# A causal attention and mixture-of-experts block: two products of a chunk's maximum and one scaling of the row sums change places in their engines' queues

### What does this kernel compute?

```python
x = x + attn(layernorm(x))        # x [4, 4096, 2048], 16 heads of 128, causal softmax
x = x + ffn(layernorm(x))         # top 2 of 8 experts (M = 512) and a shared expert (1024)
# attn: softmax(q k^T / sqrt(128), causal) @ v, then the output projection
```

### Which lines change?

The function `maxima_pe` takes over the two products of a chunk's maximum, unchanged, and is called after the slot's projection pieces instead of ahead of them. The two waits of the row sums' product name a chunk one slot further back, and `sums_before` takes in the slot's own sum. ScalarE's scaling of acc moves from before the second exponential of a chunk to before its last one (position KC - 1); in a unit's last chunk it stays before the second.

```diff
@@ slot_pe
+        if not opens_chunk(s - LAV):
+            values_pe(E, s - LAV)
+        b = s - LAV - 3
+        if b in unit_no:
+            n = unit_no[b]
+            E.wait_ge(*sum_bf.at(n))
+
+            if last_max(s, 3) is not None:
+                E.wait_ge(*mx_nb.at(last_max(s, 3)))
+            if last_max(s, 2) is not None:
+                E.wait_ge(*mx_dve.at(("b", last_max(s, 2))))
+            E.matmul(bank6[:], ones_bf[:], accb[:], start=True, stop=True).then_inc(*sum_pe.tick(n))
+
+    def maxima_pe(E, s):
         if s - 1 in chunk_no:
             n = chunk_no[s - 1]
             E.wait_ge(*mx_dve.at(("a", n)))
...
             E.matmul(bank6[:, 128:129], ones1[:], mgb[:], start=True,
                      stop=True).then_inc(*mx_pe.tick(("b", n)))
-        if not opens_chunk(s - LAV):
-            values_pe(E, s - LAV)
-        b = s - LAV - 3
-        if b in unit_no:
-            n = unit_no[b]
-            E.wait_ge(*sum_bf.at(n))
-
-            if last_max(s, 2) is not None:
-                E.wait_ge(*mx_nb.at(last_max(s, 2)))
-            if last_max(s, 1) is not None:
-                E.wait_ge(*mx_dve.at(("b", last_max(s, 1))))
-            E.matmul(bank6[:], ones_bf[:], accb[:], start=True, stop=True).then_inc(*sum_pe.tick(n))
@@ sums_before
-        done = [n for n, b in enumerate(unit_end) if b + LAV + 3 < s]
+        done = [n for n, b in enumerate(unit_end) if b + LAV + 3 <= s]
@@ slot_act
-        if 0 <= e < nB and blocks[e][3] % KC == 1 and blocks[e][3] > KC:
+        if (0 <= e < nB and blocks[e][3] > KC
+                and blocks[e][3] % KC == (1 if chunks[chunk_of[e]][5] else KC - 1)):
             n = chunk_of[e]
             E.wait_ge(*mx_al.at(n))
@@ attn_tensor
             slot_pe(E, s)
             for piece in per_slot.get(s, ()):
                 proj_pe(E, piece)
+            maxima_pe(E, s)
             if opens_chunk(s - LAV):
                 values_pe(E, s - LAV)
```

### Where does the old version spend its time?

One profiled execution on the slowest core, in us unless ns is written; L12 is line 12 of the kernel. 1 busy time (PEld: TensorE's weight loads), 2 busy tenths in 40 slices (PEclk: granted clock), 3 DMA queues, 4 the chain that ended last, 5 costly groups with the idle time before them and its releaser, 6 DMA issues.

```text
span 3683.4 us, 63419 instructions; the slowest of 8 cores (3239.2 to 3683.4 us)
## 1 busy us (share of the span) xinstructions
PE 2970.0 (81%) x14545; PEld 1303.0 (35%) x14545; DVE 1881.3 (51%) x5584; ACT 1659.4 (45%) x2843; POOL 1735.6 (47%) x1667
## 2 busy tenths in 40 slices
PE   3687888878878888888888887855899789888798
PEld 2333333333333333333333333321344344333343
DVE  5646566556556565565555665655344222222245
ACT  3446565556565565555655555654012222222100
POOL 0026666666666666666766666666011322222111
PEclk9799999999999999999999999965899899999899
DMA  5510322222222222223233342050866599998596
GB/s 180 176 48 10 50 40 37 44 40 43 43 39 43 44 33 44 40 42 43 41 41 44 36 44 31 8 95 25 204 140 144 188 325 315 314 320 275 173 352 248
DMA packets 89262, 405.12 MB, mean 110 GB/s; under 512 B 12192, under 2 KB 33840, under 8 KB 63808
## 3 DMA queue, kind: packets, MB, share of 16 engines
q0 software_dynamic: 45408, 255.08, 29.9%
q1 hardware_dynamic: 43488, 145.88, 12.2%
HBM read 430.85 MB, written 135.88 MB: 154 GB/s over the span
## 4 chain that ended last, share of the span: by engine, by line
PE 40%; POOL 26%; issue 13%; ACT 8%; DMA 5%; DVE 4%; another core or an unknown queue 2%; ACTq 1%; POOLq 1%; DVEq 0%; SPq 0%
POOL acc L775 13%; PE bank L531 12%; POOL acc L771 6%; POOL acc L780 6%; ACT pp L747 6%; PE bank L1019 5%; PE bank L1143 5%; PE bank L1030 4%; DMA xr<-hn_s,xids 3%; PE bank L1489 3%; PE bank L625 3%; PE bank L576 2%; PE bank L1624 2%; DVE sc L650 2%
## 5 line engine op out<-in xcount | busy, mean ns | idle before, releaser
L650 DVE TENSOR_SCALAR_CACHE_REDUCE sc<-bank 128x512 f32<-128x512 f32 (+1 forms) x1344 | 887.8, 661 | 866.7 <-PE bank L576 434.5
L531 PE MATMUL bank<-xnt,wsl 128*128 128x512 bf16 x4864 | 1295.5, 393 | 10.8 <-ACT xnt L446 10.7
L747 ACT ACTIVATE pp<-sc,nb 128x512 bf16<-128x512 f32 (+1 forms) x1344 | 885.5, 686 | 15.6 <-DVE nb L679 10.0
L775 POOL TENSOR_TENSOR acc<-acc,pp 128x512 f32<-128x512 f32 (+3 forms) x768 | 818.6, 1066 | 152.1 <-ACT acc L738 44.5
L625 PE MATMUL bank<-pp,v 128*128 128x512 bf16 (+1 forms) x1344 | 525.1, 391 | 219.4 <-ACT pp L747 205.2
L531 PEld LDWEIGHTS bank<-xnt,wsl 128*128 128x128 bf16 x4864 | 459.6, 100 | 518.6 <-issue 86.0
L771 POOL TENSOR_TENSOR acc<-pp 128x512 f32<-128x512 bf16 x288 | 332.1, 1153 | 609.6 <-ACT pp L747 385.7
L738 ACT ACTIVATE acc<-acc,al 128x512 f32<-128x512 f32 x288 | 207.8, 721 | 706.3 <-POOL acc L780 647.3
L576 PE MATMUL bank<-q,k 128*128 128x512 bf16 (+1 forms) x1344 | 521.1, 388 | 0.0
L780 POOL TENSOR_TENSOR acc<-acc,acc 128x512 f32<-128x512 f32 x240 | 303.9, 1266 | 51.0 <-POOL acc L775 50.8
L625 PEld LDWEIGHTS bank<-pp,v 128*128 128x128 bf16 x1344 | 134.4, 100 | 366.7 <-issue 278.5
(11 more groups left out here) (162 smaller groups left out, 3156.3 us busy)
## 6 DMA issues: line engine op xcount, KB each, us to landing
xt<-x_seq SPq DMA_DIRECT2D x44, 1024.0 KB
yb_s<-yst SPq DMA_DIRECT2D x38, 1024.0 KB
wsl<-wqkv_t POOLq DMA_DIRECT2D x48, 512.0 KB, 6.1
wgc<-wg POOLq DMA_DIRECT2D x32, 512.0 KB, 5.8
wuc<-wu POOLq DMA_DIRECT2D x32, 512.0 KB, 5.4
wdc<-wd POOLq DMA_DIRECT2D x32, 512.0 KB, 5.7
h_s<-xt SPq DMA_DIRECT2D x12, 1024.0 KB
ht<-h_s SPq DMA_DIRECT2D x12, 1024.0 KB, 7.4
```

The lines of the kernel that those rows point to most:

```text
L531: ins = E.matmul(banks[gn % 2][:], wsl[w_buf(h, kind)][:, i * 128:(i + 1) * 128], xnt[:, i * nTT * 128 + n * 512: i * nTT * 128 + (n + 1) ...
L650: E.tensor_scalar(sc[s % NS][:, 0:N], banks[2 + s % 3][:, 0:N], 1.0, None, ALU.mult, ALU.max, accum_out=cm[n % 2][:, col:col + 1]).then_in ...
L747: E.activation(pp[e % NP][:, 0:N], sc[e % NS][:, 0:N], AF.Exp, bias=nb_ap[n % 3][:], scale=1.0).then_inc(*sc_exp.tick(e))
L775: E.tensor_tensor(dst[:, j0 * 128:512], dst[:, j0 * 128:512], pp[a % NP][:, 0:512 - j0 * 128], ALU.add).then_inc(*sum_pl.tick(a))
```

### How long did it take before?

| | |
|---|---|
| time, median of 3 runs | 3700.91 us (3683.77 to 3703.84) |
| the profiled execution: its own time | 3684.93 us |
| its span, core 3 (the slowest) | 3683.4 us |
| spans of the odd cores 1, 3, 5, 7 | 3677.1, 3683.4, 3674.5, 3659.3 us |
| spans of the even cores 0, 2, 4, 6 | 3325.7, 3330.3, 3239.2, 3255.7 us |
| core 3, busy: PE, DVE, ACT, POOL | 81%, 51%, 45%, 47% |
| core 3, L738 (scaling of acc): first and last start | 244.6 and 2570.5 us |

### What did the forecast say?

The odd cores' attention was taken to be bound by a loop between GpSimd and ScalarE; 250 us from opening it plus 50 us from TensorE's stops made 300 us off 3701, forecast 3400 us, range 3290 to 3540.

### Faster or slower?

Change in run time: -8.8%.

| | before | after |
|---|---|---|
| time, median of 10 runs each | 3697.95 us | 3370.73 us |
| ratio after to before, 95% interval | | 0.912 (0.910 to 0.914) |
| span of core 3, the slowest | 3683.4 us | 3378.1 us |
| core 3, first to last start of the scores' product (L576) | 229.9 to 2559.4 us | 228.4 to 2252.7 us |
| core 3, last such start to the end of the span | 1124.0 us | 1125.4 us |

The fourth and fifth rows place the gain: attention on core 3 shrank by 305 us (2329.5 to 2024.3), which is the whole difference of the two spans, and what follows attention took the same time.

A forecast was written before the change was run, and what follows sets the result against it.

The forecast's parts named there:

- The ring: Odd cores' attention: merge, ScalarE's scaling, second exponential, then GpSimd's next chunk form a loop of 6.86 us a chunk.
- The size: Odd cores' attention: 5.8 us instead of 6.86 for each of 240 chunks, 1.05 saved each, 250 us in all.
- The moved products: TensorE no longer stops for the column maxima: 336 waits, 160 us, of which a third, 50 us, was counted.
- Three engines so close: Per attention chunk after the change: GpSimd about 5.3 us, TensorE about 5.7, VectorE not far behind; 5.8 taken.
- The even cores: They gain little and stand near 3300 us, so they do not yet set the end.
- The experts' overlap: Expert stages of both roles overlap more; nothing was added for it beyond rounding.
- The way to slower: Products behind 0.86 us of projections delay exponentials by up to 1.7 us, TensorE's clock is cut: 3760 us, chance 0.04.

### Why was the prediction right, and where its reasons were not?

The kernel was forecast at 3400 us (3290 to 3540) and took 3371.

**The ring, right.** The claim was that GpSimd and ScalarE wait for each other once a chunk: the merge ends, ScalarE scales acc, computes the second exponential, and only then GpSimd can begin the next chunk's additions. This ring is the main cause of the measured gain, and it is shown from both sides. With the scaling moved alone the kernel took 3426.3 us, 0.931 of the kernel before, and the attention stage of core 3 lost 249 of the 305 us that it lost by the whole change. With the scaling put one exponential earlier instead, so that the ring is longer, it took 3847.6 us instead of 3688.4, and the stage was 166 us longer, or 0.69 us for each of 240 chunks. With the scaling one exponential later rather than two it took 3428.2 us: opening the ring is what counts, and not how late the scaling comes. What closes the ring is only the order in ScalarE's queue, since the second exponential needs nothing of the scaling. In the trace of the kernel before it starts only behind it (ScalarE on core 3; the merge starts at 1508.66 us, GpSimd's next first addition at 1511.56):

```profile
1510.02 0.72 ACT L738 ACTIVATE acc<-acc,al 128x512 f32<-128x512 f32 x1 [1.67 <-POOL acc L780]
1510.65 1.32 ACT L747 ACTIVATE pp<-sc,nb 128x512 bf16<-128x512 f32 x2
```

ScalarE stood idle for 1.67 us there, while the negated maximum that the exponential needs had been written by 1506.31 us. The Trainium skill, page "PSUM — Partial Sum Buffer", section "Engine vs sequencer instructions", states that the queues of ScalarE, VectorE and GpSimd are strictly first in, first out; the trace agrees, with 512.6 us of ScalarE's waiting in 1900 us although exponentials stood behind the scaling.

**The size, right in sum and in part by luck.** For the ring 240 chunks at 1.05 us were forecast, 250 us, and the scaling alone gave 249. The 1.05 is the period of the ring (6.86 us) less 5.8 us, which was taken from what the closest engines were said to need. Read from the starts of the merges on core 3, two merges of one unit stood 6.99 us apart on average before, 6.12 with the scaling moved alone and 5.79 after the whole change (191 intervals each). So the 5.8 was reached only with both moves. The scaling alone gave 0.87 us in each of these, 166 us, and another 86 us in the 48 longer intervals, nearly all of them across a unit's end (20.5 us each before, 18.7 with it), which the forecast did not price by themselves. Two readings behind the 5.8 were a little high: GpSimd's instructions of a chunk add up to 4.77 us and not 4.9 (1.16 + 1.17 + 1.16 + 1.28), and TensorE's 411 of 500 us make 5.64 of 6.86 and not 5.7. For an addition of 2048 fp32 columns the Trainium skill, page "GPSIMD Engine Reference", section "Elementwise — side-by-side cycle accounting", has 4497 ns, from which 1124 ns for 512 would be the estimate. The merge, whose operands are both fp32, took 1269 ns in the trace after the change, 13% more, and the additions with a bf16 operand took 1155 ns, 3% more.

**The moved products, right in sum and wrong as a term.** The two products of a chunk's maximum, moved behind the projections, spare TensorE its stops for the column maxima. A third of these 160 us, 50 us, was counted, on the ground that much of the stops stood in slack. Moved alone, the products gave nothing: 3690.2 against 3688.4 us, ratio 1.003 (1.000 to 1.007). On top of the moved scaling they gave 56 us (3426.3 to 3370.7, and as much in the attention stage of core 3). While the ring held, all of the stop was slack; once it was open, the stop lay on the chain. The term holds only behind the other one, and the forecast did not say so: its reason for the third, slack inside the ring, is gone once the ring is open. That a third came out nearly right is luck. A part of why it is 56 and not 160 can be read in the traces. Behind the projections the column maxima arrive in time: TensorE waited 2.2 us for them in 1500 us, against 103.0 with the scaling moved alone. But a chunk's first product with v, which comes right after, now waits for VectorE's merge of the output, 33.5 us in 81 cases in that stretch against 0.5 us, and for its copy at a unit's first chunk 50.6 us against 30.7.

**"Three engines so close", right for what GpSimd needs and wrong for its part in the pace.** The 5.8 us was argued from GpSimd at 5.3, TensorE at 5.7 and VectorE close behind. GpSimd's 5.3 is borne out: in the last head of the changed kernel, which has no projections, its merges stand 5.35 us apart inside a unit, almost without a gap between its instructions. But where projections run it has slack: with 214 us of work taken from GpSimd in the changed kernel (225 additions cut from 1154 to 202 ns) the attention stage shrank by 12 us, half of that in the last head. With 62 us of products taken from TensorE the time fell by 25 us. The pace after the change is set by TensorE in a part of the slots, and at the chunks' ends by a VectorE chain that the trace shows; how much that chain costs was not measured by itself.

**The even cores, right.** The even cores were put near 3300 us and ended between 3235 and 3258, more than 100 us ahead of the odd ones. **The experts' overlap, right:** no cost was added for the expert stages of both roles running more at the same time, and core 3 took 1125 us from the last scores to the end, as before (1124).

**The way to slower did not come.** It was that the two products, each 0.86 us later, would delay every exponential and that a busier TensorE would have its clock cut, to 3760 us, a figure that was not worked out. The products moved alone cost nothing, and between 1000 and 1500 us of core 3 the granted clock went from 0.97 to 1.00 with the whole change.

### What carries over to other kernels?

When an engine waits long and often for another one, follow what that other engine waits for in turn: if the two rows of waits have nearly the same count and close over one unit of work, suspect a ring, whose period, and not any engine's busy share, sets the time. Here the rows had 195 and 194 cases. It can be opened by moving one instruction behind work that doesn't need it, and a first estimate of the gain is the ring's period less what the next slowest engine needs; here, per chunk, that came to 1.05 us and 0.87 was measured. A stop on another engine that was removed while the ring held was worth nothing here, and 56 us once the ring was open; so price the stops again after the ring is open, and in that order.

### What did the runs show of the hardware?

TensorE's granted clock on core 3 between 1000 and 1500 us was 0.97 in the kernel before, with 1921 products, and 1.00 in the changed kernel, with 2206. These are means of the two levels of 1.2 and 2.4 GHz. The number of products alone does not set it: with the products of the maximum moved alone TensorE ran 1920 in the same stretch at 0.99. In the kernel before a stretch at the lower level follows a gap of TensorE of 3.22 us. The first line is from TensorE's timeline, with its idle time in brackets, the others are from the chain of waits:

```profile
1539.88 0.58 PE L518 MATMUL tbank<-ident_bf,vtmp 128*128 128x128 bf16 x4 [3.22 <-ACT vtmp L561]
```

```profile
1541.97 1.71 PE bank L531 x4
...
1546.43 0.86 PE bank L531 x4
```

Four products took 1.71 us there and 0.86 us five microseconds later; the granted clock was 0.53 from 1540 to 1546 us and 1.00 from 1546 to 1550. The changed kernel, which waits less, also had the higher clock in this stretch, and that part of the gain was in no term of the forecast. It was not isolated.
